# One mixture-of-experts stage: second layers two pairs behind the first, six buffers in place of four

## What was changed

The second layers of a pair are issued two quarters after its first layers in place of one. `hc` has six unit buffers in place of four, so VectorE may run six units ahead of the second layers. The work of the chunk borders on the three engines moves one quarter later with them. Only the names and lines below differ.

```diff
--- before.py
+++ after.py
@@ -223,7 +223,7 @@
             experts = ExitStack()
             with experts:
                 hact = sb("hact", [P, 4, 2, TW], F32, experts)
-                hc = sb("hc", [P, 4, 2, TW], F32, experts)
+                hc = sb("hc", [P, 6, 2, TW], F32, experts)
                 obuf = sb("obuf", [P, 2, TW], F32, experts)
             retain = ExitStack()
             with retain:
@@ -555,7 +555,7 @@
                     start_out(pe, "m", g, par, c)
                 pe.wait_ge(S("mhc_ready"), U * g + u + 1)
                 for h in range(2):
-                    mm = pe.matmul(ps[half[h], 6, 0:TW], fw2[:, e, :], hc[:, u % 4, h, :], start=False, stop=(e == 3), skip_group_check=True)
+                    mm = pe.matmul(ps[half[h], 6, 0:TW], fw2[:, e, :], hc[:, (U * g + u) % 6, h, :], start=False, stop=(e == 3), skip_group_check=True)
                 mm.then_inc(S("my_mm"), 1)
 
             def step(g, par, ahead, far):
@@ -572,11 +572,7 @@
                         turn(pe, "m", ahead, 1 - par, 0)
                     if v == 1 and ahead is not None:
                         logits(pe, "m", ahead, 1 - par)
-                    if v == 3:
-                        if late(g, 1):
-                            pe.wait_ge(S("mh_added"), 2 * g)
-                        turn_back(pe, "m", g, 0)
-                    for u in (2 * v - 2, 2 * v - 1):
+                    for u in (2 * v - 4, 2 * v - 3):
                         if u >= 0:
                             outputs(g, par, u)
                         elif late(g, 1):
@@ -587,14 +583,24 @@
                     if v == 1 and late(g, 1):
                         if ahead is not None:
                             pe.wait_ge(S("mlg_used"), ahead + 1)
+                        turn_back(pe, "m", g - 1, 0)
+                    if v == 2 and late(g, 1):
+                        pe.wait_ge(S("mh_added"), 2 * g - 1)
                         turn_back(pe, "m", g - 1, 1)
                     if v == 3 and ahead is not None:
-                        pe.wait_ge(S("mh_added"), 2 * g + 1)
+                        if late(g, 1):
+                            pe.wait_ge(S("mh_added"), 2 * g)
+                        else:
+                            pe.wait_ge(S("mlg_used"), ahead + 1)
                         turn_comb(pe, "m", ahead)
 
             pe.wait_ge(S("attn_free"), 1)
             steps(pe, step)
             spread(NG - 1, (NG - 1) % 2, U - 1)
+            for u in (U - 4, U - 3):
+                outputs(NG - 1, (NG - 1) % 2, u)
+            pe.wait_ge(S("mh_added"), 2 * NG - 2)
+            turn_back(pe, "m", NG - 1, 0)
             for u in (U - 2, U - 1):
                 outputs(NG - 1, (NG - 1) % 2, u)
             pe.wait_ge(S("mh_added"), 2 * NG - 1)
@@ -1030,9 +1036,9 @@
 
                 v.wait_ge(S("mh_act"), U * g + u + 1)
                 v.wait_ge(S("mc_mm"), U * g + u + 1)
-                if late(g, 1) or u >= 4:
-                    v.wait_ge(S("my_mm"), U * g + u - 3)
-                v.tensor_tensor(hc[:, u % 4], hact[:, u % 4], ps[:, 4:6, 0:TW], ALU.mult).then_inc(S("mhc_ready"), 1)
+                if late(g, 1) or u >= 6:
+                    v.wait_ge(S("my_mm"), U * g + u - 5)
+                v.tensor_tensor(hc[:, (U * g + u) % 6], hact[:, u % 4], ps[:, 4:6, 0:TW], ALU.mult).then_inc(S("mhc_ready"), 1)
 
             def step(g, par, ahead, far):
                 top = top_two(v, "m", ahead) if ahead is not None else iter(())
@@ -1047,7 +1053,7 @@
                     if k == 2 and g == 0:
                         moe_var_v(v, "m", NG - 1, (NG - 1) % 2)
                     if k == 2 and late(g, 1):
-                        add_chunk(v, "m", g - 1, 1)
+                        add_chunk(v, "m", g - 1, 0)
                     if k == 2:
                         for _ in range(4):
                             next(top, None)
@@ -1057,8 +1063,8 @@
                     weigh(g, 2 * k)
                     for _ in range((0, 5, 6, 0)[k]):
                         next(top, None)
-                    if k == 3:
-                        add_chunk(v, "m", g, 0)
+                    if k == 3 and late(g, 1):
+                        add_chunk(v, "m", g - 1, 1)
                     if k == 0 and ahead is None:
                         v.wait_ge(S("mh_added"), 4)
                         v.wait_ge(S("mhz_added"), NG)
@@ -1071,6 +1077,7 @@
 
             steps(v, step)
             weigh(NG - 1, U - 1)
+            add_chunk(v, "m", NG - 1, 0)
             add_chunk(v, "m", NG - 1, 1)
 
         def mix2_v(v):
@@ -1334,16 +1341,17 @@
                 for k in range(U // 2):
                     act(g, 2 * k)
                     act(g, 2 * k + 1)
+                    if k == 0 and late(g, 1):
+                        evac_out(s, "m", U, g - 1, 0)
                     if k == 0 and ahead is not None:
                         evac_z(s, "m", ahead, 1 - par, 0)
-                    if k == 0 and late(g, 1):
-                        evac_out(s, "m", U, g - 1, 1)
                     if k == 0 and ahead is not None:
                         evac_z(s, "m", ahead, 1 - par, 1)
                     if k == 1 and g == 0:
                         ln_scalar(s, "m", NG - 1, (NG - 1) % 2)
+                    if k == 1 and late(g, 1):
+                        evac_out(s, "m", U, g - 1, 1)
                     if k == 2:
-                        evac_out(s, "m", U, g, 0)
                         if ahead is not None:
                             tanh_s(s, "m", ahead)
                     if k == 3 and ahead is not None:
@@ -1352,6 +1360,7 @@
                         ln_scalar(s, "r", k - 1, k - 1)
 
             steps(s, step)
+            evac_out(s, "m", U, NG - 1, 0)
             evac_out(s, "m", U, NG - 1, 1)
 
         def mix2_s(s):
```

## The computation

```python
logits = tokens @ router_w.T                      # 8 experts
rw, re = top_k(softmax(logits), 2); rw = rw / rw.sum()
combine = zeros(N, 8); combine[n, re] = rw
out = tokens
for e in range(8):
    h = gelu(tokens @ w1[e] + b1[e])              # exact gelu
    y = h @ w2[e] + b2[e]
    out = out + combine[:, e:e+1] * y
```

## Where the time went without the edit

| | before |
|---|---|
| median of 3 runs | 1125.37 us (1125.1 to 1126.29) |
| profiled execution, its own time | 1124.79 us |
| its span in the trace | 1123.0 us |
| mean granted TensorE clock | 0.967 |
| busy: PE / DVE / ACT / POOL | 87% / 66% / 39% / 22% |
| second layers of the first mixture (line 558), first and last start | 413.6 and 622.2 us |

### Its profile

The page is one execution under the profiler, slowest core; times in us unless marked ns, Lnnn a source line. Parts: engine busy times, 40 slices in busy tenths (PEclk is TensorE's granted clock), DMA queues, the critical chain, the costliest instruction groups (busy, mean ns, idle before and its releaser), DMA issues. The chain is left out here.

```text
span 1123.0 us, 18062 instructions
## 1 busy us (share of the span) xinstructions
PE 979.7 (87%) x7190; PEld 582.8 (52%) x7190; DVE 743.3 (66%) x1375; ACT 440.1 (39%) x644; POOL 251.3 (22%) x172
## 2 busy tenths in 40 slices
PE   2689976699999988999997799999679999999996
PEld 0234445467776744545453477777534444444442
DVE  1799968744545567676767488888756676666651
ACT  1010035323333344444444123323245656566653
POOL 1000035144344350000001144344222221111100
PEclk9699989899999999999999799999889999999999
DMA  8976020000000000000000000000065555585554
GB/s 184 197 169 138 0 62 27 1 4 1 1 1 1 1 29 1 1 1 1 1 1 1 15 15 29 29 29 15 3 139 128 118 133 123 125 182 127 121 124 96
DMA packets 42178, 66.69 MB, mean 59 GB/s; under 512 B 30800, under 2 KB 32816, under 8 KB 40304
## 3 DMA queue, kind: packets, MB, share of 16 engines
q1 hardware_dynamic: 41600, 64.89, 25.8%
q10 hardware_dynamic: 432, 0.59, 0.2%
q0 software_dynamic: 64, 0.07, 0.0%
HBM read 60.14 MB, written 5.36 MB: 58 GB/s over the span
## 5 line engine op out<-in xcount | busy, mean ns | idle before, releaser
L425 POOL TENSOR_TENSOR ln_rs<-ln_ve,nhalf 128x12 f32<-128x12 f32 x44 | 100.6, 2287 | 317.5 <-DVE ln_ve L382 218.9
L1365 ACT ACTIVATE hc<-ps 128x768 f32<-128x768 f32 x176 | 133.0, 807 | 78.3 <-PE ps L613 78.0
L613 PE MATMUL ps<-zc,gw1x 64*64 64x384 f32 x1408 | 132.9, 493 | 9.2 <-DVE zc L1086 9.2
L624 PE MATMUL ps<-hc,gw 64*64 64x384 f32 x1408 | 129.2, 482 | 0.0
L1086 DVE SCALAR_TENSOR_TENSOR zc<-ztm,cS 128x768 f32<-128x768 f32 x88 | 99.8, 1149 | 41.1 <-DMA cS<-router_weights 37.3
L1035 DVE TENSOR_TENSOR hc<-hact,ps 128x768 f32<-128x768 f32 x88 | 83.8, 953 | 55.3 <-PE ps L549 34.2
L1644 PE MATMUL ps<-ring,ident 128*128 128x512 f32 x224 | 99.1, 603 | 5.5 <-DVE ring L1743 2.5
L888 DVE TENSOR_TENSOR zs<-sig,ps 128x768 f32<-128x768 f32 x44 | 41.9, 954 | 84.7 <-PE ps L323 67.9
L1331 ACT ACTIVATE hact<-ps,fb 128x768 f32<-128x768 f32 x88 | 74.4, 897 | 53.5 <-PE ps L539 53.5
L624 PEld LDWEIGHTS ps<-hc,gw 64*64 64x64 f32 x1408 | 53.8, 133 | 59.7 <-issue 55.6
L613 PEld LDWEIGHTS ps<-zc,gw1x 64*64 64x64 f32 x1408 | 50.1, 134 | 60.8 <-issue 58.9
(11 more groups left out here) (238 smaller groups left out, 1696.9 us busy)
## 6 DMA issues: line engine op xcount, KB each, us to landing
cS<-router_weights SPq DMA_DIRECT2D x88, 384.0 KB, 8.7
rows<-in_x_rows_dram SPq DMA_DIRECT2D x24, 528.0 KB, 11.3
tabc<-in_tables_dram SPq DMA_DIRECT2D x11, 384.0 KB, 3.0
out_dram<-hid SPq DMA_DIRECT2D x8, 384.0 KB, 10.5
xch<-in_x_dram SPq DMA_DIRECT2D x2, 1024.0 KB, 10.2
lnbuf<-in_x_dram SPq DMA_DIRECT2D x2, 1024.0 KB, 21.6
wdyn<-dynamic_weights SPq DMA_DIRECT2D x8, 144.0 KB, 3.2
out_dram<-hid SPq DMA_DIRECT2D x4, 256.0 KB, 3.7
```

The costliest lines, as they stand in the source:

```text
L425: p.tensor_tensor(ln_rs[:, par], ln_ve[:, par], nhalf[:, :], ALU.pow).then_inc(S(ph + "rs_ready"), 1)
L613: mm = pe.matmul(ps[half[f], 2 * (u % 2) + h, 0:TW], gw1x[half[h], P * e + 64 * f:P * e + 64 * f + 64], zc[half[h], k, :], start=True, sto ...
L624: mm = pe.matmul(ps[half[h], ZX + r, 0:TW], gw2[half[r], e, :], hc[half[r], u % 4, h, :], start=(e == 0), stop=(e == 7), skip_group_check= ...
L1365: s.activation(hc[:, u % 4], ps[:, b:b + 2, 0:TW], ACT.Relu).then_inc(S("xh_act"), 1)
```

## Timing with the edit

New time over old: 1.0096, so slower.

| | before | after |
|---|---|---|
| median | 1125.83 us (4 runs, 1125.1 to 1126.91) | 1137.22 us (4 runs, 1135.04 to 1137.58) |
| ratio to before, 95% interval | | 1.0096 (1.0079 to 1.0114) |
| span of the profiled execution | 1123.0 us | 1135.6 us |
| mean granted TensorE clock | 0.967 | 0.965 |

What follows compares the result with a forecast made beforehand. TensorE bounds each group's first two quarters, VectorE the last two. Nine groups add 8.6 us, last group about 1, tail 1.5, first group returns about 1: sum 10 us, 1135.5 us, range 1129 to 1139.

Steps and rivals of the forecast that it cites:

- TensorE sets the pace in the first two quarters, VectorE in the last two: Groups of the first mixture: TensorE limits quarters one and two, VectorE three and four, where TensorE idled 0.61 us.
- The stall: First quarter: the bias matmul opening chunk 1 waits for ScalarE's copy of chunk 0 until 544.62, a new 0.85 us.
- The bias matmul's move from the second into the first quarter: Second quarter loses a bias matmul and first quarter gains one: even.
- The third quarter: Work moved out of the fourth quarter fits into TensorE's 0.61 us idle time here, at 0.1 us too much.
- A group in all: Each of nine groups: 0.85 us in its first quarter plus 0.1 in its third, 0.95 us; 8.6 us together.
- The first group: Its second quarter is emptied of a pair of second layers: about 1 us back.
- The last group and the tail: Last group also waits for the copy, about 1 us; the tail gains a pair of second layers, 1.5 us.
- The sum: Whole kernel: the costs of the groups and the end, less the gain at the start, make 10 us more.

## Review

### Why the prediction was right, and where its terms were off

The prediction was 1135.5 us, slower, range 1129 to 1139; the measured median is 1137.22 us. The main cause is the one it named: the bias matmul that opens chunk 1 was moved into the first quarter of the next group, and it waits there for a copy of chunk 0 that ScalarE makes only behind that group's first two gelus. TensorE, which sets the pace in that quarter, stands still for 0.95 us in each of nine groups. The second layers moved by one quarter, but this copy by two, from the third quarter of its own group into the first of the next. With that copy alone put into the fourth quarter of its own group, all else as changed, the kernel took 1126.59 us, 1.0003 of the kernel before (0.9991 to 1.0015).

- **TensorE sets the pace in the first two quarters, VectorE in the last two.** Held. The kernel before with only a stall of 0.78 us put into its first quarter grew by 7.3 us, about nine times the stall. In the fourth quarter a turn back and a bias matmul went away, and its length stayed 4.96 us: the turned routing weights waited 1.05 in place of 0.39 us for VectorE's add. In the changed kernel the third quarter has passed to TensorE: no idle time of its matmuls is left ahead of the spread that ends it.
- **The stall, forecast 0.85 us.** It is 0.95. The end of the copy at 544.62 less the start of the second layers at 543.79 makes 0.83; and I had put the bias matmul where the second layers had started, 0.47 us behind the transposes; without a wait it comes 0.30 us behind them. The same slip is a part, 1.5 us, of why I expected 1129 us of the kernel with the copy moved, which took 1126.59; the rest was not placed.
- **The bias matmul's move from the second into the first quarter, forecast even.** Nearly: the first quarter grew 0.20 us beyond the stall (1.15 - 0.95), and the second shrank by 0.29.
- **The third quarter, forecast +0.1 us.** It was +0.16: the moved work filled the 0.61 us in which TensorE had waited for VectorE's product, and ran over. The 0.1 does not follow from the durations that the prediction named, as 0.42 + 0.55 - 0.61 is 0.36. By start times the moved work takes 0.85 us (bias 0.37, turn back 0.48).
- **A group in all, forecast +0.95 us.** It was 1.02 in one middle group. Over the nine steps from the first group's turned routing weights to the last's it was 1.08 (19.07 to 20.15 us), 9.7 us in all. With the copy moved the step was 19.19 us: 0.96 of the 1.08 is the late copy, and 0.12 all the other moves together.
- **The first group, forecast about -1 us.** In the profiled execution of the changed kernel it saved 0.1: from the second set of transposes to the turned routing weights it took 16.80 us (409.39 to 426.19), against 16.90 (409.48 to 426.38) before. With the copy moved the same stretch took 15.22 (409.06 to 424.28), a saving of 1.7. TensorE's work in this stretch doesn't differ between the two changed kernels; the granted clock does, 0.56 against 1.00 in its first 3 us, and that is worth 1.6 us. At the full clock the term was about 0.7 us too small.
- **The last group and the tail, forecast +2.5 us.** From 598.05 to the first transposes of the next stage at 625.50 it took 27.45 us before; after, from 607.54 to 638.04, 30.50: +3.05. With the copy moved it took 28.65 (596.98 to 625.63), so 1.2 us are the added pair and bias at the end, forecast at 1.5. The other 1.85 us have two parts. The late copy held up the bias matmul by 1.25 us (3.74 us after the start of the stretch in place of 2.49), but TensorE waits for VectorE further on in this group, and after the longest of these waits only 0.51 us was left (14.43 in place of 13.92). The stall, forecast to count in full here at about 1 us, counted half. The remaining 1.34 us came behind that wait, at a lower granted clock: 0.65 and 0.67 in the two windows of 5 us that hold it, against 0.76 and 0.90 with the copy moved.
- **The sum.** The pieces of the profiled executions, 9.7 + 3.05 - 0.1, make 12.65 us, and the span grew by 12.6. Without the two parts that lie in the clock it is, by an estimate from these pieces, 9.7 + 1.7 - 1.7 = 9.7 us. The timed runs, by their ratio, grew by 10.8 (8.9 to 12.8), and the forecast was 10. So near a hit was in part luck: the nine groups were forecast 1.1 us too low, the gain in the first group 0.7 too low and the cost of the last stretch 0.8 too high, and these offset. How much of the 10.8 us lies in the clock stays open. Three of the four timed executions had spans of 1135.1 to 1135.7 us like the profiled one, and one had 1133.1; the parts were read from one execution of each kernel.

The greater distance had no wait to remove: in the kernel before VectorE's products never waited for the second layers to free a buffer, and six buffers alone took 1.0003 of its time (0.999 to 1.0016). In a middle group the change gave nothing even without the late copy. Work moved into the third quarter lengthened it, work taken out of the fourth gave nothing back because VectorE's add stood behind it, and the step was 19.19 us against 19.07. The one gain was 1.7 us in the first group; nine groups lost 1.1 and the end 1.2, and the sum is within the interval of the timed runs.

The Trainium skill, in Perfetto Trace Analysis, section "Optimizing Tensor Performance", says that independent matmul groups should rotate through PSUM banks, so that the copy of one runs beside the matmuls of the next. Here both chunks use one bank, so the opening bias matmul of a chunk must wait for the copy of the last; the trace agrees, with 0.94 us of idle time ahead of the bias matmul's weight load put down to that copy. No run here gave the chunks two banks. The runs show that the wait can be removed with one bank too, if the copy is issued earlier: 1126.59 us, as before the change.

### What to carry to other kernels

When the consumers of a software pipeline move back by a step, follow the one-buffer handovers, not only the deep buffers: here the copy of an accumulator bank moved behind two instructions that it doesn't need, in the program of an engine that runs in order. It was moved by two steps where the work that fills the bank moved by one. A copy that frees a bank belongs right behind the work that fills the bank, into idle time of the copying engine; here ScalarE was idle for 2.24 us behind the last two gelus of the chunk's own group. Before making a pipeline deeper, look for a wait that the depth would remove: if the idle time of the engine that fills the buffers doesn't name their reader, as here, more buffers have nothing to give (1.0003 of the time), and every piece of work that it moves has to be placed by which engine sets the pace in each quarter.

### What the runs showed of the hardware

The same first group ran at two granted clocks in two executions, after idle times of TensorE of the same length (2.24 us ahead of the second set of transposes in both). The windows 409.5 to 412.5 and 412.5 to 415, first of the changed kernel and then of the one with the copy moved; the columns are length, busy time of PE, PEld, DVE, ACT and POOL with counts, granted clock, DMA share and GB/s:

```profile
409.50:412.50 3.00, 3.00 (x15) 1.91 (x15) 0.95 (x1) 1.10 (x2) 2.92 (x3) 0.56 0.00 0
412.50:415.00 2.50, 2.50 (x18) 1.72 (x18) 1.04 (x2) 1.92 (x3) 0.86 (x1) 0.84 0.00 0
```

```profile
409.50:412.50 3.00, 3.00 (x23) 2.07 (x22) 1.80 (x2) 2.18 (x3) 2.92 (x3) 1.00 0.00 0
412.50:415.00 2.50, 2.14 (x15) 1.23 (x14) 1.88 (x8) 1.80 (x3) 0.54 (x1) 1.00 0.00 0
```

At 0.56 the clock was at the lower of its two levels (1.2 GHz, half of 2.4) for most of the stretch; a spread took 0.69 us in place of 0.44. The program is the same up to there, and the three other traces, of the kernel before, of the stall alone and of the six buffers alone, had 1.00 in both windows. So nothing shows the 1.6 us to be a property of the changed kernel. In the last group too the two executions differ: after idle times of 3.30 and 3.29 us, the changed kernel's spread took 0.69 us and that of the kernel with the copy moved 0.44.

```profile
621.97 0.69 PE L549 MATMUL ps<-combT,pickM 64*128 64x384 f32 x2 [3.30 <-DVE hc L1041]
```

```profile
610.90 0.44 PE L549 MATMUL ps<-combT,pickM 64*128 64x384 f32 x2 [3.29 <-DVE hc L1041]
```

The Trainium skill, TensorE: Matmul & The Clock Gate, section "What's actually happening", has the lower level as the default, which activity of the engine releases; these windows agree that the level changes within a stretch of steady work.

ScalarE's pair of gelus took 1.69 us, less than twice the 0.894 us that one has as its median: the two overlap by some 0.1 us. The Trainium skill, ScalarE: Activation LUTs, section "What ACT_TABLE_LOAD costs", states an overlap of about 93 ns for such neighbours, and the trace agrees.
